# High bf16 parts of the weights by a casting DMA instead of by GpSimd

### What does this kernel compute?

```
x = x + _L0_xattn_ref(_layernorm(x), ctx_1024, mask, ...)  # 16 heads of attention on 1601 context rows, and a gated feed-forward (Wff1, Wff2)
x = x + _L0_attn_ref(_layernorm(x), wq, bq, wk, ...)       # causal attention, 16 heads of 32
x = x + _L0_ffn_ref(_layernorm(x), W_r, W_k, W_v, ...)     # out = sigmoid(xr W_r) * (relu(xk W_k)^2 W_v)
x = x + _L1_xattn_ref(_layernorm(x), ctx_1024, ids, ...)   # three gathered context rows per token, Wqj, Wkj, Wvj, Wqi, Wki, Wvi, Wout
x = x + _L1_attn_ref(_layernorm(x), W_qkv, b_qkv, ...)     # attention in blocks of 64
x = x + _L1_ffn_ref(_layernorm(x), W_fc, ..., W_proj)      # weights made ternary (-1, 0, 1)
```

### What does the change do?

For the 32 entries from number 2 on that are split, `hi` no longer comes from four POOL additions but from one DMA that POOL itself issues, from the float32 weight in memory to the bf16 slot, cast on the way. It is issued where the first addition stood, after the wait for the slot. Then POOL waits for the staged float32 block and for the DMA's landing (a new semaphore, `high_loaded`), and makes the four subtractions in a row, with no wait between them. Entries 0 and 1, the ternary ones, SP's loads and all else are unchanged; the float32 block is still staged, so each of these weights is read from memory twice.

```diff
             def split(e):
                 src = stage[:, e % STAGED]
-                pool.wait_ge(stage_loaded[e % STAGED], 16 * (e // STAGED + 1))
+                staged = stage_loaded[e % STAGED], 16 * (e // STAGED + 1)
                 if entries[e][0] == "n":
-                    wait_slot(pool, e)
                     hi, lo = w_of(key_of[e])
                     if e < 2:
+                        pool.wait_ge(*staged)
                         for k in range(KC):
                             pool.wait_ge(q_whi, KC * e + k + 1)
                             ins = pool.tensor_tensor(lo[:, k], src[:, k], hi[:, k], ALU.subtract)
                         ins.then_inc(pool_split, 1)
                         return
+                    wait_slot(pool, e)
                     if e < 8:
                         x_wait(pool, "o_norm", e - 1 if e < 4 else B)
-                    zero = small[:, 153:154].to_broadcast([P, D])
+                    pool.dma_start(hi, entries[e][1]).then_inc(high_loaded, 16)
+                    highs[0] += 1
+                    pool.wait_ge(*staged)
+                    pool.wait_ge(high_loaded, 16 * highs[0])
                     for k in range(KC):
-                        pool.tensor_tensor(hi[:, k], src[:, k], zero, ALU.add).then_inc(pool_part, 1)
-                        parts[0] += 1
-                        pool.wait_ge(pool_part, parts[0])
                         ins = pool.tensor_tensor(lo[:, k], src[:, k], hi[:, k], ALU.subtract)
-                        if k < KC - 1:
-                            ins.then_inc(pool_part, 1)
-                            parts[0] += 1
-                            pool.wait_ge(pool_part, parts[0])
                     ins.then_inc(pool_split, 1)
                     pool.wait_ge(pool_split, e + 1)
```

More of the change, by code:

```diff
@@ L276, in build @@
         q_whi, q_ready, q_hi, q_lo = map(sem, ("q_whi", "q_ready", "q_hi", "q_lo"))
+        high_loaded = sem("high_loaded")
         stage_loaded = [sem(f"stage_loaded{i}") for i in range(STAGED)]
@@ L3165, in split @@
                     ins.then_inc(pool_split, 1)
-            parts = [0]
+            parts, highs = [0], [0]
             ctx_rows = a["ctx_1024"].rearrange("b s d -> (b s) d")
```

### What did one profiled run look like?

How to read it: one execution, slowest core, us unless ns; L and a number is a source line. 1 busy time by engine, 2 the same in 40 slices (tenths; PEclk the granted TensorE clock), 3 DMA queues, 4 the chain that set the end, 5 groups by cost and what they waited for, 6 DMA issues and landing times.

```text
span 1397.8 us, 29219 instructions
## 1 busy us (share of the span) xinstructions
PE 1272.1 (91%) x11502; PEld 729.5 (52%) x11502; DVE 905.0 (65%) x2053; ACT 583.4 (42%) x1165; POOL 502.6 (36%) x424
## 2 busy tenths in 40 slices
PE   6878999999999999999897879898999998789998
PEld 3436777788444444444354554444445455555553
DVE  6869999989342323005577784858885576666751
ACT  3547999999422222310323252322222333242520
POOL 3002200000683347344055100654840079995300
PEclk9989999999999999999999979999899999799999
DMA  7223443210220116620001000311320001110001
GB/s 224 72 61 112 121 160 109 72 50 25 61 90 30 60 60 166 182 90 30 30 33 32 32 31 0 121 61 53 115 82 1 0 31 33 62 62 1 1 23 38
DMA packets 57031, 91.53 MB, mean 65 GB/s; under 512 B 14408, under 2 KB 14920, under 8 KB 56904
## 3 DMA queue, kind: packets, MB, share of 16 engines
q1 hardware_dynamic: 49288, 74.73, 17.3%
q10 hardware_dynamic: 5696, 8.76, 2.2%
q0 software_dynamic: 1920, 6.29, 1.4%
HBM read 87.67 MB, written 2.10 MB: 64 GB/s over the span
## 4 chain that ended last, share of the span: by engine, by line
PE 67%; DVE 24%; issue 4%; ACT 4%; DMA 0%; DVEq 0%; POOL 0%; POOLq 0%; ACTq 0%
PE psum L674 41%; PE psum L1026 7%; PE psum L1350 4%; PE psum L683 3%; PE psum L912 2%; DVE stats L2149 2%; DVE big L2365 2%; DVE big L2359 2%; PE psum L1038 1%; PE psum L887 1%; DVE big L2117 1%; PE psum L689 1%; PE psum L1338 1%; DVE stats L2522 1%; PE psum L905 1%
## 5 line engine op out<-in xcount | busy, mean ns | idle before, releaser
L3141 POOL TENSOR_TENSOR ring_hi<-stage,small 128x512 bf16<-128x512 f32 x128 | 140.7, 1099 | 547.7 <-DVE big L2384 307.6
L674 PE MATMUL psum<-y_mem,ring_hi 128*128 128x512 bf16 x896 | 273.1, 387 | 8.0 <-DVE y_mem L2087 3.7
L674 PE MATMUL psum<-ring_hi,y_mem 128*128 128x512 bf16 x576 | 171.9, 384 | 6.3 <-DVE ring_lo L2702 3.3
L674 PE MATMUL psum<-y_mem,ring_lo 128*128 128x512 bf16 x448 | 173.1, 386 | 0.0
L3144 POOL TENSOR_TENSOR ring_lo<-stage,ring_hi 128x512 bf16<-128x512 f32 x128 | 154.3, 1206 | 10.0
L674 PEld LDWEIGHTS psum<-y_mem,ring_hi 128*128 (+1 forms) x896 | 87.5, 99 | 112.4 <-issue 10.5
L1472 ACT ACTIVATE big<-psum 100x512 bf16<-100x512 f32 (+3 forms) x208 | 109.4, 558 | 26.8 <-PE psum L683 21.7
L674 PE MATMUL psum<-ring_lo,y_mem 128*128 128x512 bf16 x352 | 116.7, 383 | 0.9 <-DVE ring_lo L2814 0.9
L674 PEld LDWEIGHTS psum<-ring_hi,y_mem 128*128 128x128 bf16 x576 | 56.6, 99 | 71.7 <-issue 7.1
L2473 DVE TENSOR_TENSOR side<-psum,ybuf 128x512 f32<-128x512 f32 x32 | 22.1, 692 | 110.9 <-ACT ybuf L1717 110.9
L2365 DVE TENSOR_TENSOR big<-psum,big 100x512 bf16<-100x512 f32 x128 | 87.0, 680 | 9.0 <-ACT big L1472 8.4
(11 more groups left out here) (275 smaller groups left out, 2814.1 us busy)
## 6 DMA issues: line engine op xcount, KB each, us to landing
big<-in_ctx_dram SPq DMA_DIRECT2D x64, 200.0 KB
stage<-in_L_xattn_Wff_dram SPq DMA_DIRECT2D x12, 1024.0 KB, 5.4
ybuf<-in_ctx_dram SPq DMA_DIRECT2D x50, 200.0 KB
ybuf<-in_L_ffn_W_fc_dram ACTq DMA_DIRECT2D x16, 256.0 KB, 2.7
ybuf<-in_L_ffn_W_proj_dram ACTq DMA_DIRECT2D x16, 256.0 KB, 2.9
stage<-in_L_ffn_W_fc_dram SPq DMA_DIRECT2D x4, 1024.0 KB, 5.3
stage<-in_L_ffn_W_proj_dram SPq DMA_DIRECT2D x4, 1024.0 KB, 5.0
stage<-in_L_xattn_Wout_dram SPq DMA_DIRECT2D x3, 1024.0 KB, 5.1
```

Of the source, the lines that this page charges most:

```text
L674: ins = pe.matmul(bank, l, r, start=n == 0, stop=n == len(passes) - 1)
L3141: pool.tensor_tensor(hi[:, k], src[:, k], zero, ALU.add).then_inc(pool_part, 1)
```

### What were the times without the change?

| | |
|---|---|
| Time, median of 3 runs (us) | 1404.16 (1404.12 to 1409.43) |
| Profiled execution: its time / its span (us) | 1399.6 / 1397.8 |
| PE busy | 1272.1 us, 91% of the span |
| DVE busy | 905.0 us, 65% |
| ACT busy | 583.4 us, 42% |
| POOL busy | 502.6 us, 36%, 424 instructions |
| DMA | 91.53 MB, mean 65 GB/s |
| of it issued by POOL (software queue) | 6.29 MB |

### What was expected?

PE and DVE bound the chain (67% and 24%), POOL costing only by holding DVE up at six places. Gains 1.5 + 2.5 + 3.5 + 3.0 + 1.5 + 1.0 = 13.0 us; 1404.2 - 13.0 = 1391 us, range 1383 to 1406.

### What happened to the run time?

Faster: a run takes 0.83% less time than it did.

| | before | changed |
|---|---|---|
| Time, median (us) | 1404.12 (1400.44 to 1409.43, 7 runs) | 1391.76 (1390.06 to 1396.9, 7 runs) |
| Ratio to before | | 0.9917, 95% interval 0.9902 to 0.9931 |
| Span of the profiled execution (us), granted clock | 1397.8, 0.964 | 1388.1, 0.963 |
| POOL busy | 502.6 us, 424 instructions | 385.6 us, 328 instructions |
| DMA | 91.53 MB | 108.30 MB |

The changed kernel is faster by 0.8%, 12.4 us; 1391 us were forecast. The sign was right, and so was the mechanism at most of the six places. That the number came out so close is partly luck: a loss that I had set at nothing stands against a gain in TensorE's clock at C that I had not counted, and by the two profiles the change is worth 9.7 us, not 12.4.

What follows compares the result with a forecast made beforehand.

Steps and rivals of the forecast that it cites:

- C: 893 to 904 us (split of Wki): seven slowed DVE mixing instructions; 3.3 us of PE idle to be had, gain 3.0.
- D: 961 to 971 us (split of Wvi): DVE's norm slowed by 3.5 us; gain 1.5, as subtractions hold up its last instructions.
- B: 797 to 807 us (split of Wqi): seven slowed DVE instructions, 5.0 us, inside PE's wait of 8.76; gain 3.5.
- F: 1022 to 1030 us (w1n o): `logic` of the second half, 5.6 us too long; gain 1.0, as subtractions also meet `combined`.
- batch 1: First attention: four small DVE instructions slowed, together 2.3 us too long; gain 1.5.
- A: 657 to 667 us: five slowed DVE instructions, 4.1 us too long; gain 2.5, limited by PE's idle time of 2.51.
- point 5: DMA traffic: 32 more MB read costs nothing, queues nearly idle; beside context loads perhaps 1 us or so.
- L: Time of a casting DMA from issue to landing; taken as 8 us, ends 5.4 and 14.6.
- T: Time a block takes, cast landing plus 4.7 us of subtractions: 12.7 us against 9.4 before, ends 10 and 19.4.
- the slow cast: Rival: blocks take longer than the weights' room, so PE waits for weights; above 1405 us, chance 0.14.
- The hold only moves: Rival: subtractions fall on DVE's critical stretches again, A excepted; 1399 us (1397 to 1405), chance 0.26.
- The ceiling of 1382: Rival: all 22 us gained, which needs subtractions that hit nothing; below 1386 us, chance 0.10.

Runs made afterwards that it cites:

- `cast_twice`: Changed kernel with the cast of entries 2 and 3 in quarters, and each cast of entries 4 and later made twice in a row; 1394.0 us, ratio 0.9925.
- `changed_again`: The changed kernel itself, same program, run again beside later experiments; 1394.0 us, ratio to before 0.992.

### Why was the prediction right, step by step?

The forecast's 13.0 us stand against 9.7 in the profiles and 12.4 in the medians. The mechanism held; the closeness of the number is partly luck. The attention came out 5.2 us worse than forecast and D 1.1; C came out 2.1 better, of which 1.8 are clock, B 0.6 and F 0.4; and the medians hold 2.7 us that the profiles don't.

| Step | forecast gain | measured (changed; others with the cast) |
|---|---|---|
| first attention (batch 1, and DMA traffic at nothing) | 1.5 | -3.7 (-2.7) |
| A | 2.5 | 2.3 (2.2 to 2.8, but -0.3 in `cast_twice`) |
| B | 3.5 | 4.1 (2.3 to 3.8, and -0.5 in `changed_again`) |
| C | 3.0 | 5.1 (4.2 to 5.2) |
| D | 1.5 | 0.4 (0 to 0.9 where nothing was moved; `cast_twice` -1.2) |
| F | 1.0 | 1.4 (1.1 to 2.2) |
| 350 to 650, 675 to 790, behind 1061 | 0 | 1.7 + 1.4 - 3.0 |
| sum | 13.0 | 9.7 in the profiles, 12.4 in the medians |

- *The mechanism* (POOL's tensor instructions hold DVE up, and only a few places matter) was right, shown by the additions put back. Its rule, that DVE instructions with operands in SBUF wait for POOL, is too wide: BATCH_NORM_STATS2 reads `ybuf` and kept its 0.68 us beside a subtraction (the kernel before):

```profile
123.02 1.16 POOL L3144 TENSOR_TENSOR ring_lo<-stage,ring_hi 128x512 bf16<-128x512 f32 x1
...
123.44 0.68 DVE L2149 BATCH_NORM_STATS2 stats<-ybuf 100x6 f32<-100x512 f32 x1
```

- *The step that failed* is point 5, "DMA traffic: nothing", with "1 us or so" for batches 1 and 2. It cost 2.46 + 1.81 = 4.3 us of waiting. I had looked at the chain's 0% of DMA, which says only that no load was late before. What I should have looked at is how long after its issue DVE uses each context load (4.8 and 3.7 us), and what a megabyte queued ahead of it does to that (6.1 and 5.5). Batch 1's gain was there (the offset is -1.4 at 127.7, up from +0.4) and was lost 2 us later.
- *C was undersized* by the clock: PE's idle time of 3.34 us was followed by a low clock, and both went together.
- *D and F*: the landing at 5.6 us after issue, not 8, let Wvi's subtractions begin at 957.33, right in the norm; that cost four instructions at 1.1 us, as the forecast had feared for another L, and the norm's gain was gone at its end (0.0 us up to 978). F's ceiling of 5.6 was not had even with no subtractions (2.5).
- *L and T*: 7.4 us, and 12.3 us from cast to cast in the feed-forward (362.42 to 423.89, five blocks), forecast 8 and 12.7. The rooms were right but one, Wvi's, which the change itself makes smaller. PE waited for no split.
- *The rivals*: the slow cast is refuted (T is 12.3, and a cast made twice, with a T of 17 to 19, costs 5.6 us at two places and still leaves the kernel faster than before). "The hold only moves" is true of D and of F. The ceiling of 1382 was not reached even without the subtractions behind mixn r (1387).
- The rule on descriptors of GpSimd's DMAs (the Trainium skill, SBUF — State Buffer, "SBUF: two separate sides") showed no price here: in DVE's densest stretch, at 122.48, the issue took 1.00 us, elsewhere 0.76 to 0.81, and no cast of the changed kernel landed later than 9.4 us after its issue.
- *Medians and profiles* differ by 2.7 us in what the change is worth. The profiled execution of before had a clock of 0.964, the mean of its 36 executions beside the experiments was 0.960: it was a quick one, 4.6 us below the median, the one of the changed kernel only 1.7. Taking the step from the median gave 1391, from the profiled time 1386.6 where 1390.06 was measured; so the step of 13.0 was 3.5 too large by the profiles, and the median hid that.

### What carries over to other kernels?

Where two engines hold each other up, price an engine's work by what the other one does at that moment, and by whether anything waits for it there: 19 of 32 blocks were worth nothing here, two of these cost 4 us, and the gain lay in a few stretches of 10 us. A load taken out of an engine and given to a DMA has to be laid against the loads that are just in time, not against the mean use of the queues. And after a change has made DVE faster, each room that was read behind a slow DVE has to be read again.

### What did the runs show of the hardware that I had not expected?

- Two executions of one program on one core differed by 13.6 us, with clocks of 0.963 and 0.953. Worked out as (1 - clock) x span / 0.5, the time at the lower level was 103 and 132 us. Over the 113 executions of the kernels here that stand beside the first result and the experiments, each against the mean of its kernel, a microsecond more at the lower level goes with 0.3 us more of span (correlation 0.73). A difference of 3 us between two kernels of this kind is hardly to be had from medians of six executions. The offsets, stage by stage, help where two executions of one kernel agree in a stage (A, C, D and F, within 0.2 us), and not where they don't (B and behind 1061, 4.6 and 4.8 us apart), unless the clock is read with them.
- POOL went on 5.5 to 5.8 us after it had issued a cast of 1 MB at A, C and D, and 9.3 us after that of w1n k (issued at 992.28, subtractions from 1001.54), beside which SP's load of the next staged block runs. Neither the cast nor its issue slowed DVE: at A thirteen small instructions of the norm beside a cast took 0.16 to 0.17 us each, and during the issue at 122.48 a small instruction with operands in SBUF (122.57) took 0.17.
- Four subtractions in a row took 4.49 us at D, 5.04 at A and 6.16 beside the mixing at C: POOL is held up in turn.
